# Token slots of a block in group-first order: a strided moving operand, and one store per quad

**Profiler page.** How to read it: one execution, slowest core, us unless ns; L and a number is a source line. 1 busy time by engine, 2 the same in 40 slices (tenths; PEclk the granted TensorE clock), 3 DMA queues, 4 the chain that set the end, 5 groups by cost and what they waited for, 6 DMA issues and landing times.

```text
span 387.9 us, 8365 instructions
## 1 busy us (share of the span) xinstructions
PE 292.3 (75%) x2609; PEld 239.9 (62%) x2609; DVE 286.8 (74%) x728; ACT 221.9 (57%) x484; POOL 188.9 (49%) x165
## 2 busy tenths in 40 slices
PE   4879197987667677469999998988789595677444
PEld 4737066766156464359898987886689494455322
DVE  1964956479799965759999969468778884887563
ACT  4768445564067676549898974555565342556232
POOL 2035505331058775545565554187846500788770
PEclk9959786556655557759999999999976867555555
DMA  7999900000002121142545455465554212133331
GB/s 214 325 222 387 386 27 0 2 2 0 2 24 56 51 53 41 41 142 46 136 113 137 104 131 118 96 152 121 118 134 102 65 33 51 40 106 109 81 80 66
DMA packets 55389, 39.88 MB, mean 103 GB/s; under 512 B 37660, under 2 KB 49692, under 8 KB 54708
## 3 DMA queue, kind: packets, MB, share of 16 engines
q1 hardware_dynamic: 42804, 29.25, 26.7%
q0 software_dynamic: 12384, 10.10, 10.8%
q10 hardware_dynamic: 160, 0.01, 0.0%
HBM read 20.08 MB, written 19.14 MB: 101 GB/s over the span
## 4 chain that ended last, share of the span: by engine, by line
PE 39%; DVE 25%; issue 10%; DMA 10%; ACT 8%; POOL 4%; SPq 2%; DVEq 1%; POOLq 0%; ACTq 0%
PE banks L951 9%; DMA xs<-sorted_y,back 5%; PE banks L943 4%; PE banks L942 4%; POOL xs L1424 4%; PE banks L851 4%; DMA w_raw<-in_L_ffn_w 4%; DVE tok L1232 3%; PE banks L907 3%; PE banks L742 3%; PE banks L732 3%; DVE cand L1316 2%; DVE tok L1230 2%; DVE chosen L1322 2%; ACT fold L609 2%
## 5 line engine op out<-in xcount | busy, mean ns | idle before, releaser
L1418 POOL DMA_INDIRECT sorted_x<-xs,addr x64 | 76.2, 1191 | 66.7 <-ACT xs L576 35.1
L1424 POOL DMA_INDIRECT xs<-sorted_y,back x64 | 75.5, 1180 | 59.5 <-issue 47.8
L621 ACT CAST chosen<-cand 76x256 f16<-76x256 f32 x64 | 25.8, 405 | 55.6 <-DVE cand L1316 55.2
L576 ACT CAST xs<-banks 76x512 f16<-76x512 f32 x64 | 37.2, 582 | 34.6 <-PE banks L851 34.5
L951 PE MATMUL banks<-w_all,power 128*128 x368 | 53.2, 291 | 3.7 <-ACT filt L615 2.7
L851 PE MATMUL banks<-shared,tok 128*76 128x131 f16 x256 | 34.8, 274 | 23.6 <-ACT wcol L577 12.9
L951 PEld LDWEIGHTS banks<-w_all,power 128*128 128x128 f32 x368 | 48.7, 206 | 5.6 <-issue 5.1
L1309 DVE SCALAR_TENSOR_TENSOR power<-banks,fold 128x512 f32<-128x512 f32 x46 | 31.6, 687 | 22.3 <-ACT fold L609 17.7
L1300 DVE COPY work<-w_all 128x512 uint16 (+1 forms) x184 | 42.6, 299 | 6.5 <-issue 5.6
L851 PEld LDWEIGHTS banks<-shared,tok 128*76 128x76 f16 x256 | 25.7, 166 | 31.3 <-DVE tok L1232 19.6
L1232 DVE SCALAR_TENSOR_TENSOR tok<-perm,local,tok 128x304 f16<-128x304 f16 x80 | 42.8, 535 | 2.8
(11 more groups left out here) (185 smaller groups left out, 606.0 us busy)
## 6 DMA issues: line engine op xcount, KB each, us to landing
sorted_x<-zeros SPq DMA_DIRECT2D x2, 2944.0 KB, 31.3
w_raw<-sorted_x SPq DMA_DIRECT2D x22, 256.0 KB, 3.3
sorted_y<-filt SPq DMA_DIRECT2D x96, 32.0 KB
sorted_y<-enh SPq DMA_DIRECT2D x88, 32.0 KB
w_raw<-in_L_ffn_w SPq DMA_DIRECT2D x5, 512.0 KB, 16.4
xs<-in_x SPq DMA_DIRECT2D x8, 256.0 KB, 5.5
out<-cen_sq SPq DMA_DIRECT2D x8, 256.0 KB, 2.4
shared<-in_t_fwd SPq DMA_DIRECT2D x1, 1024.0 KB, 8.2
```

The source lines that it names most:

```text
L576: nc.scalar.copy(sorted_t[n % SORT_RING].rearrange("g (a b n) -> g a b n", a=2, b=2), sorted_rows[:, :, :, 0:2 * C]).then_inc(sorted_done, 1)
L1418: nc.gpsimd.indirect_dma_start(out=sorted_x[k].rearrange("(g s) c -> g (s c)", s=GRP), out_offset=bass.IndirectOffsetOnAxis(ap=addr[:, k, ...
L1424: nc.gpsimd.indirect_dma_start(out=yl[m % YL_RING], out_offset=None, in_=sorted_y[k].rearrange("(g s) c -> g (s c)", s=GRP), in_offset=bas ...
```

**Old kernel.**

- time, median of 3: 390.43 us (388.82 to 393.95)
- profiled execution: 390.09 us, span 387.9 us
- TensorE busy: 292.3 us (75%)
- VectorE busy: 286.8 us (74%)
- ScalarE busy: 221.9 us (57%)
- GpSimd busy: 188.9 us (49%)
- granted TensorE clock, mean: 0.746

**Reference program.**

```python
x = x + conv(_ln_c(x))            # a spectral filter over 32x32 images, 16 middle channels
t = _to_tokens(x)                 # 8192 tokens of 64 channels
v = _ln_t(t)
probs = softmax(v @ gate_w + gate_b)
top_probs, top_idx = top_k(probs, 2); top_probs /= sum(top_probs)
dispatch = sum(one_hot(top_idx, 16) * top_probs[..., None], axis=-2)
hidden = silu(v @ w1[e]) * (v @ w2[e])        # 64 -> 128, for each expert e of 16
t = t + sum_e dispatch[..., e] * (hidden[e] @ w3[e])
out = _from_tokens(t)
```

**Modification.** The slots of a block are taken in the order group, slot instead of slot, group. The moving operand of the up matmuls is the same 128 columns of `xt` per block, but its innermost run is now 4 columns that lie 128 f16 elements (256 bytes) apart, where it was 32 columns side by side. `y` then comes out with one partition per row of the block, so that a quad is stored in one transfer of 128 KB instead of four of 32 KB over 32 partitions each. Waits on the stores count one transfer in place of four.

```diff
             def store_y(q):
                 k, i = q // NQ, q % NQ
-                rows = sorted_y[k][i * BLK:(i + 1) * BLK, :].rearrange("(b g s) c -> s g b c", b=QUAD, s=GRP)
                 sp.wait_ge(y_done, q + 1)
-                for s in range(GRP):
-                    sp.dma_start(rows[s], ys[q % YS_RING][s * GBLK:(s + 1) * GBLK, :].rearrange("g (b c) -> g b c", b=QUAD)).then_inc(y_stored[q % YS_RING], 16)
+                sp.dma_start(sorted_y[k][i * BLK:(i + 1) * BLK, :].rearrange("(b p) c -> p b c", p=P),
+                             ys[q % YS_RING].rearrange("p (b c) -> p b c", b=QUAD)).then_inc(y_stored[q % YS_RING], 16)
...
-                    act.wait_ge(y_stored[q % YS_RING], 16 * GRP * (q // YS_RING))
+                    act.wait_ge(y_stored[q % YS_RING], 16 * (q // YS_RING))
...
-                tokens = xt[:, n % 2, (i % 2) * BLK:(i % 2 + 1) * BLK].rearrange("p (s b g) -> p b s g", s=GRP, b=QUAD)
+                tokens = xt[:, n % 2, (i % 2) * BLK:(i % 2 + 1) * BLK].rearrange("p (s b g) -> p b g s", s=GRP, b=QUAD)
...
-                        pool.wait_ge(y_stored[r], 16 * GRP * len(range(r, NQ * (m // HT + 1), YS_RING)))
+                        pool.wait_ge(y_stored[r], 16 * len(range(r, NQ * (m // HT + 1), YS_RING)))
```

**Estimate beforehand.** The prediction took TensorE's up matmuls to bound the expert steps at the full clock. From 390.4 us, +21 us (11, 8 and some 2 of latency) and -1.2 us for removed store issues gave about 410 us, range 387 to 428.

**Outcome.** The edit cost 36.2% of the run time.

The changed kernel takes 532.16 us (median of 10, 530.4 to 533.6) against 390.32 us before: 1.3622 times the time, 95% interval 1.3578 to 1.3667. It is 142 us slower. All ratios here, and their intervals, are worked out from the fast runs alone, so that they are not always the quotient of the two medians beside them.

The account below looks back on a forecast made before the run.

Parts of the forecast that it names:

- Where and which way: In the 46 expert steps, TensorE busy 42.40 of 45 us: every ns added to a matmul counts nearly in full.
- The price of one strided matmul: Up matmuls on TensorE: strided reads at half rate, about 107 ns instead of 55 ns, 0.82 us more per step.
- How the price was derived from VectorE: VectorE reductions, 673 to 678 ns contiguous and 1022 ns strided, about 0.7 ns more per element, suggested TensorE suffers too.
- the case that the read costs as much per column as on VectorE: Up matmuls on TensorE: a strided read as costly per column as on VectorE would give over 430 us.
- No cost at the half clock: Expert steps before 180 us and in part after 280 us: the strided read costs nothing.
- About 30 steps at the full clock: Expert steps that pay: 14 or so bound by TensorE, +11 us; 16 in the second half, +8 us.
- Only 0.6 of the cost exposed in the second half of the steps: 16 later full-clock steps, where TensorE also waits for VectorE and ScalarE: about 0.6 of the cost shows, +8 us.
- The single store is worth about 1.2 us: After the last quad, store issues from 326.07 to 327.36 us leave the path: -1.2 us.

**Why the prediction was wrong.**

The main cause: the strided moving operand makes each of the 736 up matmuls take 0.22 us instead of 0.055 us at the full clock (0.107 us at the half). With only that read put back, and the single store kept, the kernel took 390.41 us, 0.999 of the kernel before (0.9962 to 1.0017); with only the four stores put back it took 534.2 us. The read takes the same 128 columns as before, only in another order, in which each column lies in another 16-byte piece of memory than the one before it. Of the 142 us lost, the up matmuls took 114 us; the other matmuls of the expert steps took 43 us more, mostly at the half clock that came with the strided read, and 14 us of former waits were absorbed. The change as a whole took 532.16 us, where the prediction said 410 us with a range of 387 to 428.

- **Where and which way: right.** The prediction put the loss on TensorE in the 46 expert steps, because nearly every ns of a matmul counts there, and named the strided read. The stage from first to last up matmul grew from 147.7 to 290.1 us, which is the whole 142 us.
- **The price of one strided matmul: wrong, the step that failed.** The estimate was half rate, 107 ns, as at the half clock. Measured were 220 ns, four times the 55 ns. The 113 ns between the estimate and the measurement, over 736 matmuls, are 83 us. The price follows how often the read moves on to another 16-byte piece (a line): about 1.75 ns per move, and 128 moves in the change. How many different lines the columns lie in doesn't matter: it is 16 before and after. A kernel that went through nine patterns showed 57 to 59 ns for a stride of 4 bytes, 115 to 117 ns for 8 bytes, 227 ns for 16 bytes and 220 ns for 256 bytes; runs of 2 adjacent columns, 256 bytes apart, took 113 ns and runs of 4 took 57 ns. The page SBUF — State Buffer of the Trainium skill, section Door 1, names the 16-byte line and a penalty for each crossing to a new one. The trace agrees as soon as the moves take longer than the columns themselves, at 64 moves and more; 32 moves took 57 ns and cost nothing.
- **How the price was derived from VectorE: not sound.** Reductions on VectorE over 512 f32 took 673 to 678 ns with adjacent elements and 1022 ns with a stride of 128 bytes. The prediction took the difference, 0.7 ns more per element, and then chose a smaller surcharge for TensorE (52 ns on 128 columns, 0.4 ns each) without a row for it. The whole strided reduction, with its fixed part, is 1022 / 512 = 2.0 ns per element, which is near the 1.72 ns per column measured on TensorE. TensorE takes an adjacent f16 column in 0.43 ns, so that the same time per move is a far larger factor on it. On TensorE the nine patterns show that the moves set the time and aren't added to the engine's own; for VectorE this is an inference from one stride, and the two reductions also differ in what they compute. The prediction did name, outside its range, the case that the read costs as much per column as on VectorE, with over 430 us. Taken as the whole 2.0 ns per column that comes near the measured price; taken as 0.7 ns more per column it gives 142 ns a matmul (55 and 87), which is still too little.
- **No cost at the half clock: wrong.** It was argued that a read at half rate hides behind the half clock. For a read of that price this nearly holds: runs of 2 took 113 ns at the half clock, adjacent columns 107 ns. But the read of the change took 220 ns at either level, so that at the half clock each matmul still cost 113 ns more.
- **About 30 steps at the full clock: too few.** In the kernel before, the up matmuls of 41 of the 46 steps start 56 ns apart (a short wait within a few of them aside) and only those of 5 steps 107 ns apart. Even at the estimated 107 ns the up matmuls would have taken 31 us more in all (736 times 107 ns, less 47.8 us), where the prediction had 25 us and let 19 of them come out. Measured were 161.6 us in place of 47.8 us, +114 us.
- **The clock of everything else: left out.** The mean granted clock of the stage fell from 0.92 to 0.53, though TensorE was idle for only 1.1 of its 290 us, and eight down matmuls took 1.71 us at the half clock and 0.89 us at the full one. The other matmuls took 43 us more. With the read alone put back the clock was 1.00 again from 195 to 280 us, which ties it to the strided read; how the slow read leads to the half clock no run here shows.
- **Only 0.6 of the cost exposed in the second half of the steps: too little here.** TensorE was idle for 15.5 us in the stage before and for 1.1 us after; of the 157 us of added TensorE work (114 and 43) the waits absorbed 14 us, and the rest came out in full. A small surcharge might have hidden behind the waits to the share that was assumed; no run here has one.
- **The single store is worth about 1.2 us: nearly so in the trace, open in the time.** From ScalarE's last result to the landing of the last store it took 2.9 us before and 1.97 us after, 1.0 us less. The kernel with the single store and the old read took 0.999 of the time (0.9962 to 1.0017), which allows for that gain and for none.

An attempt to get adjacent columns by letting ScalarE permute the tokens while it copies them out of PSUM took 410.62 us, 1.0528 times before (1.045 to 1.0605): the matmuls were fast again, but each copy of 1024 columns grew from 1.01 to 2.45 us and stood on the path, and TensorE's idle time in the stage went from 15.5 to 31.4 us. With the single store found to cost nothing, the copy is what is left to explain those 20 us; copies with another split of reads and writes weren't tried.

**What to carry to other kernels.**

Go through a moving operand in the order in which it is read, and count how often the read goes on to another 16-byte line. It is not the number of elements that counts, nor that of different lines: the same 128 columns in the same 16 lines took 56 ns in one order and 220 ns in the other. About 1.75 ns for each move bounded the f16 matmuls of this kernel, so that runs of 4 adjacent columns (or a stride of 4 bytes) were free and single columns cost four times. When a rearrangement saves transfers that are off the path, look at which engine then reads in the awkward order and how many ns per column it has to lose. And when a matmul in a stage bound by TensorE gets slower, reckon the clock of all its neighbours as open too.

**What was unexpected of the hardware.**

- The strided read takes the same 220 ns per 128 columns beside either level of the clock, and the moves to another 16-byte line set it: 32 moves 57 ns, 64 moves 113 to 117 ns, 128 moves 217 to 233 ns. Of the patterns with 128 moves one lies in 64 different lines (227 ns), one in 32 (231 to 233 ns) and two in 16 (217 and 220 ns).
- The jump itself is free: runs of 4 adjacent columns 256 bytes apart read as fast (57 ns) as runs of 32.
- TensorE was granted half of its clock while the profile shows it busy for 60 of 60 us, with strided matmuls in the stretch; with adjacent columns it held the full clock while busy 42.43 of 45 us.
- A ScalarE copy of 1024 f16 per partition from PSUM took 2.45 us when it wrote with a stride of 8 bytes, against 1.01 us when it wrote adjacent elements.
